# Ten loads of x with their statistics dealt over twelve steps, and the maxima's transfer issued by ScalarE

### What is the reference?

```python
d = layernorm(x)                                  # over the 256 features
q, k, v = d @ Wq.T + bq, ctx @ Wk.T + bk, ctx @ Wv.T + bv   # 16 heads of 16
z = softmax(q k^T) v                              # no scaling of q k^T
x = x + (layernorm(z + d) * gamma + beta)         # attention block
z2 = layernorm(x) * ln_g + ln_b
w = top-2 of softmax(z2 @ rW + rb), normalised    # 8 experts
x = x + sum_e w_e * (gelu(z2 @ W1_e + b1_e) @ W2_e + b2_e)
```

### What was edited?

x from batch 12 on comes in ten loads of two batches instead of four of five, issued behind the key stacks of batches 1 to 10. The statistics of its twenty batches are dealt over steps 0 to 4 (eight of them) and 6 to 11 (twelve). The third and fourth part of x are batches 12 to 19 and 20 to 31 instead of 12 to 21 and 22 to 31; their variances are computed in steps 5 and 13 instead of 2 and 4. ScalarE, VectorE and GpSimd have their first 21 steps written out instead of 9, and SyncE 12 instead of 6. The transfer of `m_part` is issued by ScalarE, right behind its copy, instead of by SyncE.

```diff
-X_LOADS = [slice(0, FIRST), slice(FIRST, 12), slice(12, 17), slice(17, 22), slice(22, 27), slice(27, B)]
-X_LOAD_BEHIND = {1: 2, 2: 3, 3: 4, 4: 5}
-X_SUM_AT = {(n // 5, (1, 4, 7, 9, 10)[n % 5]): 12 + n for n in range(20)}
+X_LOADS = [slice(0, FIRST), slice(FIRST, 12)] + [slice(b, b + 2) for b in range(12, B, 2)]
+X_LOAD_BEHIND = {n + 1: n + 2 for n in range(10)}
+X_SUM_AT = {(0, 4): 12, (0, 9): 13, (1, 9): 14, (2, 4): 15, (2, 9): 16, (3, 4): 17, (3, 9): 18, (4, 4): 19}
+X_SUM_AT.update({(6 + n // 2, (4, 9)[n % 2]): 20 + n for n in range(12)})
+X_VARIANCE_AT = {5: 2, 13: 3}
-X_PARTS = [slice(0, FIRST), slice(FIRST, 12), slice(12, 22), slice(22, B)]
+X_PARTS = [slice(0, FIRST), slice(FIRST, 12), slice(12, 20), slice(20, B)]
...
# SyncE
-                        for m in due(turn, i, s, 1, "SP", "max"):
-                            sp.wait_ge(m_copied, m.index + 1)
-                            sp.dma_start(q_stack[MROW:MROW + 3, m.slot, :, 0:Q], m_part[:]).then_inc(m_stacked[m.slot], 16)
-                pipeline(sp, iteration, last=9)
+                pipeline(sp, iteration, first=3)
# GpSimd
-                    if isinstance(turn, int) and i in (-2, 2, 4):
-                        inverse_deviation_x({-2: 1, 2: 2, 4: 3}[i])
-                pipeline(pool, iteration, first=2)
+                    if isinstance(turn, int) and i in (-2, 5, 13):
+                        inverse_deviation_x({-2: 1, 5: 2, 13: 3}[i])
+                pipeline(pool, iteration, first=6)
# ScalarE
-                    if isinstance(turn, int) and i in (1, 5):
-                        act.wait_ge(nb0_ready, {1: 2, 5: 3}[i])
-                    if not isinstance(turn, int) and i == 0:
-                        act.wait_ge(nb0_ready, len(X_PARTS))
+                    if isinstance(turn, int) and i in (1, 9, 17):
+                        act.wait_ge(nb0_ready, {1: 2, 9: 3, 17: 4}[i])
...
                             nc.scalar.activation(m_part[:], tr[0:3 * H, 0:Q], ACT.Copy).then_inc(m_copied, 1)
+                            act.wait_ge(m_copied, b.index + 1)
+                            act.dma_start(q_stack[MROW:MROW + 3, b.slot, :, 0:Q], m_part[:]).then_inc(m_stacked[b.slot], 16)
...
-                pipeline(act, iteration, first=2)
+                pipeline(act, iteration, first=6)
# VectorE
-                        if isinstance(turn, int) and i in (2, 4) and 4 <= s < 12:
-                            x_variance_step({2: 2, 4: 3}[i], s - 4)
+                        if isinstance(turn, int) and i in X_VARIANCE_AT and 4 <= s < 12:
+                            x_variance_step(X_VARIANCE_AT[i], s - 4)
-                    if isinstance(turn, int) and i in (-1, 3, 5):
-                        x_offset({-1: 1, 3: 2, 5: 3}[i])
-                pipeline(dve, iteration, first=2)
+                    if isinstance(turn, int) and i in (-1, 6, 14):
+                        x_offset({-1: 1, 6: 2, 14: 3}[i])
+                pipeline(dve, iteration, first=6)
```

More of the change, by code:

```diff
@@ L770, in iteration @@
                         pool.wait_ge(tail_const, 16 * 2)
-                    if isinstance(turn, int) and i == 5:
+                    if isinstance(turn, int) and i == 13:
                         for k in range(2, len(X_LOADS)):
@@ L1244, in iteration @@
                             queries_high(a)
+                        if isinstance(turn, int) and 6 <= i < 18 and i % 3 < 2 and s == 5:
+                            act.dma_start(w1_s[:, i % 3, i // 3 - 2, :], w1[i // 3 - 2, i % 3 * 128:i % 3 * 128 + 128, :]).then_inc(w1_loaded, 16)
                         if not isinstance(turn, int) and i < 2 and s == 5:
@@ L1667 @@
 POOL_PLACE = {"u": 1, "k_low": 15, "rstd": 3, "y": 6, "q_low": 12, "rstd2": 12, "t": 7, "k_rest": 13, "q_rest": 8, "m_rest": 10, "m_low": 11, "xb": 4}
-SP_PLACE = {"zf": 7, "ctx": 3, "q": 14, "k": 14, "zout": 4, "max": 10, "zin": 14}
+SP_PLACE = {"zf": 7, "ctx": 3, "q": 14, "k": 14, "zout": 4, "zin": 14}
 PLACE = {"PE": PE_PLACE, "ACT": ACT_PLACE, "DVE": DVE_PLACE, "POOL": POOL_PLACE, "SP": SP_PLACE}
```

### What did one profiled run look like?

The page is one execution under the profiler, slowest core; times in us unless marked ns, Lnnn a source line. Parts: engine busy times, 40 slices in busy tenths (PEclk is TensorE's granted clock), DMA queues, the critical chain, the costliest instruction groups (busy, mean ns, idle before and its releaser), DMA issues.

```text
span 830.1 us, 26296 instructions
## 1 busy us (share of the span) xinstructions
PE 748.1 (90%) x8080; PEld 584.2 (70%) x8081; DVE 629.8 (76%) x1781; ACT 564.5 (68%) x1469; POOL 535.6 (65%) x609
## 2 busy tenths in 40 slices
PE   7888989999999999999999997545979887999995
PEld 4556666767777777777777674435968787999995
DVE  7688998988999999999999897793446773454542
ACT  3466777878888888888888885443655553666663
POOL 5433757777777767768767665336466555677773
PEclk9999999999999999999999999755989998999998
DMA  8566775777687786787786867711334332433432
GB/s 215 148 145 156 153 157 121 167 169 162 155 190 153 164 181 141 182 162 158 170 171 150 190 143 180 207 11 50 52 57 63 52 51 53 76 62 62 62 66 25
DMA packets 154000, 104.43 MB, mean 126 GB/s; under 512 B 68364, under 2 KB 149560, under 8 KB 153816
## 3 DMA queue, kind: packets, MB, share of 16 engines
q1 hardware_dynamic: 135502, 79.47, 43.7%
q0 software_dynamic: 10944, 14.10, 10.6%
q10 hardware_dynamic: 7498, 10.18, 4.1%
HBM read 36.65 MB, written 17.33 MB: 65 GB/s over the span
## 4 chain that ended last, share of the span: by engine, by line
PE 57%; DVE 11%; DMA 11%; POOL 7%; issue 6%; SPq 5%; ACT 2%; DVEq 1%; ACTq 0%; POOLq 0%
PE s_row L1015 10%; PE pj L910 7%; PE s_row L924 7%; PE pj L879 6%; PE zt L956 6%; PE s_t L944 6%; PE pj L1026 4%; PE zt L1026 4%; SPq L668 3%; DMA stack_x<-in_x 2%; DVE negmax L1401 2%; DMA zscr<-zn 2%; PE pj L897 2%; DMA stack_x<-k_part 2%; DMA z_in<-zscr 1%
## 5 line engine op out<-in xcount | busy, mean ns | idle before, releaser
L1401 DVE TENSOR_REDUCE negmax<-s_row 100x1 f32<-100x361 f32 x512 | 251.2, 523 | 21.7 <-PE s_row L924 17.2
L1220 ACT ACTIVATE p_t<-s_t 128x400 f32<-128x400 f32 x384 | 187.9, 499 | 80.9 <-PE s_t L944 73.0
L924 PE MATMUL s_row<-stack_x,q_stack 125*128 125x361 bf16 x512 | 132.0, 318 | 16.8 <-DVE negmax L1401 9.6
L944 PE MATMUL s_t<-q_stack,stack_x 128*128 128x100 bf16 x1536 | 128.3, 210 | 11.4 <-ACT p_t L1220 8.5
L740 POOL DMA_INDIRECT out_x<-index_space,idx_s x56 | 90.1, 1609 | 71.1 <-DMA out_x<-index_space,idx_s 26.3
L944 PEld LDWEIGHTS s_t<-q_stack,stack_x 128*128 128x128 bf16 x1536 | 93.7, 99 | 56.0 <-issue 31.0
L1015 PE MATMUL s_row<-w_qkv,v_aug 128*128 128x128 f32 x912 | 117.7, 285 | 0.5 <-DVE v_aug L1496 0.5
L1015 PEld LDWEIGHTS s_row<-w_qkv,v_aug 128*128 128x128 f32 x912 | 112.7, 201 | 0.9 <-DVE v_aug L1496 0.8
L1406 DVE TENSOR_SCALAR p_t<-p_t 128x1200 f32<-128x1200 f32 x128 | 100.9, 788 | 11.2 <-ACT p_t L1220 11.1
L910 PE MATMUL pj<-w_qkv,ct 128*128 128x256 f32 x384 | 104.8, 395 | 0.3 <-ACT k_rest L1141 0.3
L956 PE MATMUL zt<-p_t,v_aug 128*32 128x100 f32 (+1 forms) x3072 | 95.6, 258 | 0.9 <-DVE p_t L1406 0.8
(11 more groups left out here) (247 smaller groups left out, 1414.0 us busy)
## 6 DMA issues: line engine op xcount, KB each, us to landing
stack_x<-k_part SPq DMA_DIRECT2D x192, 192.0 KB, 3.6
q_stack<-q_part SPq DMA_DIRECT2D x192, 64.0 KB, 2.0
ct<-in_ctx_t SPq DMA_DIRECT2D x32, 361.0 KB, 4.4
stack_x<-in_w ACTq DMA_DIRECT2D x8, 512.0 KB, 6.2
w_s<-in_w ACTq DMA_DIRECT2D x14, 256.0 KB, 3.0
zscr<-zn SPq DMA_DIRECT2D x32, 100.0 KB
z_in<-zscr SPq DMA_DIRECT2D x32, 100.0 KB
zf_d<-zf_s SPq DMA_DIRECT2D x32, 100.0 KB
```

The lines of the kernel that those rows point to most:

```text
L924: nc.tensor.matmul(s_row[h % 2][:, 0:KEYS], q_stack[0:MROW, b.slot, h, :], k_stack[0:MROW, b.slot, h, 0:KEYS], start=True, stop=True).then ...
L944: last = nc.tensor.matmul(s_t[g % 2][:, j * Q:j * Q + Q], k_stack[:, b.slot, h, kt * 128:kt * 128 + 128], q_stack[:, b.slot, h, 0:Q], star ...
L1220: nc.scalar.activation(p_t[:, quad % 2, kt, :], s_t[g % 2][:, 0:4 * Q], ACT.Exp).then_inc(exp_done, 1)
L1401: v.tensor_reduce(negmax[:, b.slot, h:h + 1], s_row[h % 2][0:Q, 0:KEYS], AXIS.X, ALU.max, negate=True).then_inc(max_done, 1)
```

### What were the times without the change?

| | |
|---|---|
| median of 3 runs | 833.36 us (832.18 to 835.68) |
| profiled execution, its own time | 831.98 us |
| its span | 830.1 us |
| TensorE matmul busy | 748.1 us (90%) |
| VectorE busy | 629.8 us (76%) |
| ScalarE busy | 564.5 us (68%) |
| GpSimd busy | 535.6 us (65%) |
| granted TensorE clock, mean | 0.955 |

### What happened to the run time?

New time over old: 1.0238, so slower.

The changed kernel took 853.45 us, a median of 4 runs (851.72 to 855.33), against 833.32 us for the kernel before; the ratio is 1.0238, with a 95% interval of 1.0212 to 1.0264. It is slower by 20 us. The profiled execution has a span of 849.8 us against 830.1.

The account below looks back on a forecast made before the run. VectorE and what it waits for bound the kernel until about 180 us, TensorE later. The terms 833.4 - 5.5 + 0.5 + 1.5 gave 829.9 us; the forecast was 829.5 us, range 823 to 836.

Parts of the forecast that it names:

- Early relief of VectorE: First 140 us: 10 to 11 us of statistics, variance and waiting for x leave VectorE; half, 5.5 us, is saved.
- The cost of the moved x work: Later steps: twelve moved statistics add 0.84 us to VectorE, which has free time there; cost about 0.5 us in all.
- ScalarE's issue: Every batch: ScalarE issues the maxima's transfer, about 0.81 us, mostly absorbed; 0.05 us for each of 30 batches, 1.5 us.
- The strongest way to the other side: The issue delays exponentials freeing TensorE's score banks, 0.3 us in each of 30 batches, 9 us: 837 us; no separate chance.

Follow-up runs that it names:

- the changed kernel with the one changed load: The changed kernel with only GpSimd's read of its scatters' wait count made a bounded load: 851.41 us, against 853.45 us without it.

### Why was the prediction wrong?

The prediction was 829.5 us with a range of 823 to 836; the kernel took 853.45 us. The main cause is ScalarE's issue of the transfer of the maxima, standing ahead of an exponential that TensorE waits for. Put into the kernel before, with x left as it was, it raised the time from 832.23 to 854.13 us. Taken out of the changed kernel, it lowered the time from 851.41 us (the changed kernel with the one changed load that all these runs share) to 834.72 us.

- **Early relief of VectorE, priced at 5.5 us: right for the early steps, but it did not reach the end.** The prediction said that taking statistics, one variance and waits for x out of the first 140 us would bring half of VectorE's relief to the end. By the copy of batch 5's maxima the changed kernel was ahead by 7.4 us (117.43 against 124.81 us), and from 40 us up to there TensorE's waits for VectorE's row maxima had fallen from 6.0 to 0.7 us. No run tried this relief apart from the longer written-out part of the streams. What became of the lead even without ScalarE's issue stands in the next point.

- **The cost of the moved x work, priced at 0.5 us: wrong.** The prediction charged twelve statistics of 0.42 us against VectorE's free time, let the variance move for nothing, and put nothing for SyncE's queue. With only the x part of the change, the lead over the kernel before fell from 7.9 us at batch 6 to 1.3 by batch 15. About 3.0 us of this went in the six steps that now hold two statistics each; the next step, without one, was as short as before (15.37 against 15.46 us). In four of the six TensorE waited 2.6 us in all for the maxima's transfer, which left SyncE late: in one of them behind an issue of 3.53 us that took 2.68 later. When ScalarE issued it behind one more exponential, only 0.60 us of such waiting was listed and the six steps were about as long (95.5 and 95.8 us), so this part is only partly explained. The other 3.6 us went in the step of the last twelve batches' variance and the one behind it. The variance's first operation took 2.22 us, and TensorE stood for 1.52 us behind the row maxima queued after it. The prediction had read this operation as 1.192 us each time; that is the mean of one of 0.16 and one of 2.22 us. In the timed runs the x part alone brought no gain at all: 834.72 us against 832.23 (ratio 1.0045, 1.0019 to 1.0070).

- **ScalarE's issue, priced at 0.05 us a batch, 1.5 us in all: the step that failed.** The prediction found 5.10 us of 40 free on ScalarE, about 2 us a step, and let that absorb 0.8 us. The full steps grew from 15.32 to 16.07 us, by 0.75 us, which by estimate is about 22 us over some 30 batches; put in without the x part, the issue cost 21.9 us. ScalarE did have the room: with the issue moved behind one more exponential, all 32 issues stayed on ScalarE and the full step was 15.32 us again (that kernel took 839.21 us, as it lost time in the last batches). What counted was the place. The scores go through two banks, so a group of scores can't be written before ScalarE's exponential has read the group two earlier. ScalarE reached that exponential 1.33 us after its copy of the maxima instead of 0.41, and TensorE, which has no free time in these steps, went from one score group to the next in 2.07 us instead of 1.42.

- **The strongest way to the other side, named at 837 us: the right mechanism, less than half the size.** It had the issue delay the exponentials that free the score banks by 0.3 us in a batch. It was 0.75. The 0.81 us of SyncE's issue could be read in the trace of the kernel before, and with only two banks nearly the whole of it reached TensorE. The prediction gave this too little weight beside ScalarE's free time, with a chance of 0.18 for any result slower by over 0.5%.

- **The two parts are not additive.** The ratios alone are 1.0045 and 1.0285, together 1.0238. With the x part alone TensorE waited 4.8 us for the maxima's landing; in the changed kernel, where ScalarE issues, no such wait is listed. That fits, but was not tested by itself.

The Trainium skill, page "DMA: Bandwidth & Descriptors", section "Issuing engines are not separate DMA queues", says that issuing from another engine saves only the issuing sequencer's time, which it calls usually small beside the transfer. In these traces SyncE gave up an issue of 0.81 us a batch and ScalarE took on one of 0.73 us: for a transfer of 9.4 KB, ahead of an exponential that TensorE waits for, 0.73 us was not small.

### What carries over to other kernels?

A transfer's issue is work in the stream of the engine that issues it, and a free share of that engine's time says nothing of what it costs: look up which instruction stands right behind it and who waits for that one. Here, with two banks between ScalarE and TensorE, an issue of 0.73 us lengthened every full step by 0.75 us; one exponential later the same issue cost the full steps nothing. Before a small, urgent transfer is moved between queues, look also at what large transfers share the new queue: here one step at the end took 23.1 us instead of 16.3 where the transfer was issued behind 512 KB loads.

### What did the runs show of the hardware?

A small VectorE operation with two inputs in SBUF, the first of a variance, took 2.22 us or 0.17 us, and what differed was whether a GpSimd operation was already running when it began. VectorE, GpSimd and TensorE in the changed kernel, from their timelines:

```profile
257.58 2.22 DVE L1352 TENSOR_TENSOR ln<-stats 100x12 f32<-100x12 f32 x1
```

```profile
256.86 1.39 POOL L816 TENSOR_TENSOR u<-z_in,td 100x256 f32<-100x256 f32 x1
258.21 1.55 POOL L807 TENSOR_TENSOR k_part<-k_rest,k_part 128x722 bf16<-128x722 f32 x1
```

```profile
260.30 0.77 PE L923 MATMUL s_row<-stack_x,q_stack 125*128 125x361 bf16 x2 [1.52 <-DVE negmax L1402]
```

VectorE's operation ended at 259.80 us, 0.04 us after the second GpSimd operation. With only the x part of the change in the kernel, the same operation of the eight-batch variance began at 122.11 us, ahead of GpSimd's at 122.25 us, and took 0.17 us; that of the twelve-batch variance again took 2.22 us, from 249.72 us, and ended 0.04 us after the second of two GpSimd operations. That the one holds up the other is read from these times and was not tried by itself. The Trainium skill, page "SBUF — State Buffer", section "Who interferes with whom", says that a VectorE instruction with two SBUF inputs contends with a GpSimd instruction that reads SBUF, and that the one that issues second is blocked. The trace agrees for the first GpSimd operation, which was running when VectorE's began; the second began 0.63 us after VectorE's, and VectorE's still ended behind it.

In step 5 of the changed kernel TensorE's clock fell shortly after this operation of the eight-batch variance (2.21 us from 122.87 us). Three windows of the changed kernel, before, in and behind the fall (length, busy time of PE, PEld, DVE, ACT and POOL with their instructions, granted clock, share of the DMA engines, GB/s):

```profile
120.00:126.00 6.00, 4.39 (x52) 2.81 (x50) 5.31 (x8) 4.80 (x11) 4.69 (x6) 1.00 0.33 83
127.00:133.00 6.00, 6.00 (x39) 4.92 (x42) 4.54 (x17) 4.35 (x11) 3.91 (x6) 0.51 1.09 238
134.00:140.00 6.00, 5.62 (x65) 3.86 (x61) 4.76 (x16) 3.47 (x11) 2.61 (x4) 1.00 0.37 68
```

TensorE had been busy 4.39 of 6 us, and from 127 to 133 us ran at a granted clock of 0.51, about the lower of its two levels, 1.2 GHz. The changed kernel with the bounded load alone shows the same step without the fall. Its first two windows, as far from the same operation (2.21 us from 124.04 us):

```profile
121.17:127.17 6.00, 4.39 (x52) 2.81 (x50) 5.32 (x8) 4.80 (x11) 4.97 (x6) 1.00 0.35 86
128.17:134.17 6.00, 5.78 (x67) 4.31 (x68) 5.93 (x19) 4.84 (x13) 3.87 (x6) 1.00 1.08 238
```

TensorE had been just as busy, 4.39 of 6 us, and kept the upper level. So neither this operation nor the pause behind it explains the fall by itself, and its cause stays open. The step took 20.8 us with the fall and 18.3 us without it.
